# Late tables moved from VectorE to GpSimd and the preparation reordered in a fused tower of token mixing, attention and expert layers

### Which function is being tuned?

```python
A = jnp.exp(A_abslog + 1j * A_phase); dtA = jnp.log(A)          # (64 rows, 64 modes)
Cc = Cc * (A - 1.0) / dtA
K = jnp.einsum('chn,hnl->chl', Cc, jnp.exp(dtA[:, :, None] * t)) # t = 0..1023
h = 2.0 * K.real                                                 # (32, 64, 1024)
h = concat([cls_tok, h], axis=1)                                 # (32, 65, 1024)
# attention over the head entries of each token; softmax over d of the keys
q, k, v = LN(h) @ Wq + bq, LN(h) @ Wk + bk, LN(h) @ Wv + bv      # 32 / 8 / 8 heads of 32
h = h + softmax(einsum('bsdh,bseh->bsde', q, k) / sqrt(32)) @ v
# linear layer plus rank-16 updates of 16 experts
n = LN(h)
h = h + n @ W.T + bias + einsum('ebsr,eor,e->bso', n @ A.T, Bf, coeffs * scales)
```

### What was edited?

- The modes and the gates no longer have three transfers of their own ahead of the weights: they are columns of the constants (`cst`), the first transfer of ScalarE's queue.
- The operations of the late tables leave VectorE. GpSimd does them, in four parts (`late_first`, `late_second`, `late_products`, `late_third`) that stand ahead of `queries(i + 1)` in steps 2, 3, 4, 5 and again 6, 7, 8, 9. ScalarE's and TensorE's shares move to steps 4, 5 and 8, 9.
- In the preparation `mag` and `rest` come behind the sum `ksum`; the ring of query weights has 6 places for 4; the units stand in another order, and with them the lists of all four engines.
- The class row's second variance, and GpSimd's scaling and bias for it, go from the start to step 16.
- In the start, `scores(1)` stands ahead of `cls_attention()` on TensorE, `h_transposed(2, 0)` ahead of `high(13)` on ScalarE, and VectorE does `powers_first(3)` behind the attention of group 1.

Not shown: names of semaphores, arguments of functions and the host's packing of the constants.

```diff
 Z_B, Z_A, Z_V, Z_ALL = 0, 16, 24, 32
-RING = 4
+RING = 6
 HEAD = 32
...
-UNITS = [("w", 0), ("w", 1), ("w", 2), ("w", 3), ("w", 4), ("kv", 3), ("w", 5), ("kv", 2), ("kv", 1), ("w", 6),
+UNITS = [("w", 0), ("w", 1), ("w", 2), ("w", 3), ("w", 4), ("w", 5), ("kv", 3), ("kv", 2), ("kv", 1), ("w", 6),
          ("kv", 0), ("q", 0), ("q", 1), ("w", 7)]
...
 C_OFF = C_POW + Z_ALL
-C_ALL = C_OFF + 1
+C_MODE = C_OFF + 1
+C_GATE = C_MODE + 2 * H
+C_ALL = C_GATE + 4
 ROUND = 1.5 * 2.0 ** 23
...
 def weights():
-    for i in range(2):
-        sp.dma_start(mode[N * i:N * i + N, :, :], modes).then_inc(modes_in, 16)
-    sp.dma_start(gate[:, 0:4], gates).then_inc(gate_in, 16)
     for i in range(4):
...
+def late_first(r):
+    hs = late_heads(r)
+    t, a, p_ = late_turns[:, :, :], late_arg[:, :, :], power(LATE)
+    if r:
+        pool.wait_ge(late_mapped, r)
+    else:
+        pool.wait_ge(bias_summed, 1)
+    tt0(t, wide(t_hi, hs), p_, ALU.mult)
+    link0(g.tensor_scalar(a, t, ROUND, ROUND, ALU.add, ALU.subtract))
+    tt0(t, t, a, ALU.subtract)
+    tt0(a, wide(turn_rest, hs), p_, ALU.mult)
+    tt0(t, t, a, ALU.add)
+def late_second(r):
+    hs = late_heads(r)
+    t, a, p_ = late_turns[:, :, :], late_arg[:, :, :], power(LATE)
+    tt0(t, t, off.unsqueeze(2).to_broadcast([P, LATE, Z_ALL]), ALU.add)
+    link0(g.tensor_scalar(a, t, ROUND, ROUND, ALU.add, ALU.subtract))
+    g.tensor_tensor(a, t, a, ALU.subtract).then_inc(late_args, 1)
+    pool.wait_ge(late_args, r + 1)
+    g.tensor_tensor(t, wide(al, hs), p_, ALU.mult).then_inc(late_mags, 1)
+def late_products(r):
+    hs, a, m = late_heads(r), late_arg[:, :, :], late_turns[:, :, :]
+    pool.wait_ge(late_sines, r + 1)
+    pool.wait_ge(late_exps, r + 1)
+    g.tensor_tensor(tab[:, hs, T_B1:T_B2], a[:, :, Z_B:Z_A], m[:, :, Z_B:Z_A], ALU.mult).then_inc(late_base, 1)
+    g.tensor_tensor(a[:, :, Z_A:], a[:, :, Z_A:], m[:, :, Z_A:], ALU.mult).then_inc(late_base, 1)
...
-def scale_second(n, tok, var, rs):
-    pool.wait_ge(s["var2_ready"], n + 1)
-    link(g.tensor_tensor(rs, var, half[:, :], ALU.pow))
+def scale_second(n, tok):
+    pool.wait_ge(s["var2_ready"], n)
+    link(g.tensor_tensor(rs2, var2, half[:, :], ALU.pow))
     t = tok[:, :, :].rearrange("p k a -> p (k a)")
...
+def cls_scale_second():
+    pool.wait_ge(s["cls_var"], 1)
+    link(g.tensor_tensor(cls_rs2, cls_var2, half[:, :], ALU.pow))
+    t = cls_htok[:, :, :].rearrange("p k a -> p (k a)")
+    g.tensor_tensor(t, t, ffn_bias[:, :], ALU.add).then_inc(s["cls_biased"], 1)
...
     powers_second(3)
-    scale_second(0, cls_htok, cls_var2, cls_rs2)
-    scale_second(1, htok[1], var2, rs2)
+    scale_second(1, htok[1])
...
         scale_first(i + 1)
+    if one_of(i, 2, 6):
+        late_first((i - 2) // 4)
+    if one_of(i, 3, 7):
+        late_second((i - 3) // 4)
+    if one_of(i, 4, 8):
+        late_products((i - 4) // 4)
+    if one_of(i, 5, 9):
+        late_third((i - 5) // 4)
+    if load:
         queries(i + 1)
...
         powers_second(i + 2)
+    if attend and not load:
+        cls_scale_second()
     if attend:
-        scale_second(i, htok[u], var2, rs2)
-    if one_of(i, 4, 6):
-        late_third((i - 4) // 2)
+        scale_second(i, htok[u])
...
 def high(n):
     _, hi, _, bank = unit(n)
-    if UNITS[n] == ("kv", 2):
-        act.wait_ge(wq_summed, K)
+    if UNITS[n][0] == "kv":
+        act.wait_ge(wq_summed, RING if UNITS[n][1] == 3 else K)
     act.wait_ge(unit_done, n + 1)
...
     a_.activation(gate[:, 6:7], ones[:, 0:1], ACT.Exp)
-    act.wait_ge(modes_in, 2 * 16)
+    act.wait_ge(const_in, 16)
     a_.activation(small[:, 6, :], al, ACT.Exp).then_inc(mags_done, 1)
...
     seed(1)
+    seed(2)
+    mean_high(0)
     act.wait_ge(mags_ready, 1)
     a_.activation(mag[:, :, :], mag[:, :, :], ACT.Exp).then_inc(mags_done, 1)
-    seed(2)
     act.wait_ge(z_arg_ready, 1)
     a_.activation(small[:, 7, :], small[:, 7, :], ACT.Sin, scale=TWO_PI).then_inc(sines_done, 1)
-    mean_high(0)
+    high(0)
     act.wait_ge(args_ready, 1)
     a_.activation(arg[:, :, :], arg[:, :, :], ACT.Sin, scale=TWO_PI).then_inc(sines_done, 1)
-    high(0)
     high(1)
...
     seed(5)
+    high(3)
     mean_high(1)
-    high(3)
+    high(4)
     seed(6)
-    high(4)
+    seed(7)
     high(5)
-    seed(7)
+    high(6)
+    high(7)
     act.wait_ge(mapped, 2)
...
     seed(8)
-    high(6)
     mean_high(2)
-    high(7)
     high(8)
...
     keys(1)
+    h_transposed(2, 0)
     high(13)
-    h_transposed(2, 0)
     h_by_token(2, htok[0])
...
         h_by_token(i + 1, htok[1 - u])
+    if one_of(i, 4, 8):
+        late_waves((i - 4) // 4)
+    if one_of(i, 5, 9):
+        late_parts((i - 5) // 4)
     if attend:
         attended_hi(i, u)
-    if one_of(i, 3, 5):
-        late_waves((i - 3) // 2)
-    if one_of(i, 4, 6):
-        late_parts((i - 4) // 2)
     if load:
...
     expert(1)
+    expert(2)
     pe.wait_ge(ksum_ready, 1)
...
     m.then_inc(mean_done, 1)
-    expert(2)
     for n in range(3):
         less_mean(n)
+    whole(3)
     pe.wait_ge(maps_in, 16)
...
     to_parts(2, small[:, 7, :], 512 + H).then_inc(mapped, 1)
-    whole(3)
+    whole(4)
     pe.wait_ge(v_copied, 1)
...
     mm(F[:, 0:512], ones[:, :], kv_sum[:, :], start=True, stop=True).then_inc(mean_done, 1)
-    whole(4)
     whole(5)
+    whole(6)
+    whole(7)
     to_parts(0, tab[:, first, T_B1:T_B2], 0)
...
     to_parts(2, arg[:, :, Z_A:Z_V], 768).then_inc(mapped, 1)
-    whole(6)
+    whole(8)
     pe.wait_ge(parts_copied, 2)
...
     mm(F[:, 512:1024], ones[:, :], q_sum[:, :].unsqueeze(1).to_broadcast([P, 2, GD]), start=True, stop=True).then_inc(mean_done, 1)
-    for n in range(7, PROJECTED):
+    for n in range(9, PROJECTED):
         whole(n)
...
     pe.wait_ge(s["whole_done"], 2)
+    scores(1)
     pe.wait_ge(unit_lo, PROJECTED + 1)
     cls_attention()
-    scores(1)
     queries_keys_hi(2, 0)
...
     pe.wait_ge(late_base, 2 * (r + 1))
-    pe.wait_ge(s["htok_ready"], 2 * r + 5)
+    pe.wait_ge(s["htok_ready"], 4 * r + 6)
     low = late_arg[:, :, Z_V:]
...
     run(second_half(1 - u)[F1_SECOND:]).then_inc(s["f1_done"], 1)
-    if one_of(i, 5, 7):
-        pe.wait_ge(late_copied, 3 * ((i - 3) // 2))
+    if one_of(i, 6, 10):
+        pe.wait_ge(late_copied, 3 * ((i - 2) // 4))
     if load:
...
         queries_keys_hi(i + 1, 1 - u)
-        if one_of(i, 4, 6):
-            late_mapped_by((i - 4) // 2)
+        if one_of(i, 5, 9):
+            late_mapped_by((i - 5) // 4)
         queries_keys_lo(i + 1, 1 - u)
...
-def variance_second(n, tok, var):
-    if later(n):
-        dve.wait_ge(s["h2b_ready"], n)
-    variance(tok, bn[:, 1, :], mv2, var, "var2_ready", n + 1)
+def variance_second(n, tok):
+    if later(n, 2):
+        dve.wait_ge(s["h2b_ready"], n - 1)
+    variance(tok, bn[:, 1, :], mv2, var2, "var2_ready", n)
+def cls_variance_second():
+    variance(cls_htok, bn[:, 1, :], mv2, cls_var2, "cls_var", 1)
 def rows(n, w):
-    dve.wait_ge(s["h2b_ready"], n + 1)
+    dve.wait_ge(s["h2b_ready"], n)
     for half_, (done, name) in enumerate((("f0_done", "y0_done"), ("f1_done", "y_ready"))):
...
-    dve.wait_ge(modes_in, 2 * 16)
+    dve.wait_ge(const_in, 16)
     link0(v.tensor_copy(phr[:, 0, :], ph))
...
-    dve.wait_ge(a_in, 16)
-    v.tensor_reduce(gate[:, 5:6], lora_a[:, 1, :].unsqueeze(1), AX_X, ALU.add).then_inc(lora_summed, 1)
-    dve.wait_ge(gate_in, 16)
-    v.tensor_tensor(gate[:, 0:2], gate[:, 0:2], gate[:, 2:4], ALU.mult).then_inc(gated, 1)
-    dve.wait_ge(gated, 1)
-    dve.wait_ge(lora_summed, 2)
-    v.scalar_tensor_tensor(gate[:, 4:6], gate[:, 4:6], -1.0 / L, gate[:, 0:2], ALU.mult, ALU.mult).then_inc(lora_shift, 1)
-    dve.wait_ge(lora_shift, 1)
-    for q in range(2):
-        v.tensor_scalar(lora_a[:, q, :], lora_a[:, q, :], gate[:, q:q + 1], gate[:, 4 + q:5 + q],
-                        ALU.mult, ALU.add).then_inc(lora_scaled, 1)
-    dve.wait_ge(const_in, 16)
...
+    dve.wait_ge(a_in, 16)
+    v.tensor_reduce(gate[:, 5:6], lora_a[:, 1, :].unsqueeze(1), AX_X, ALU.add).then_inc(lora_summed, 1)
+    v.tensor_tensor(gate[:, 0:2], cst[:, C_GATE:C_GATE + 2], cst[:, C_GATE + 2:C_ALL], ALU.mult).then_inc(gated, 1)
+    dve.wait_ge(gated, 1)
+    dve.wait_ge(lora_summed, 2)
+    v.scalar_tensor_tensor(gate[:, 4:6], gate[:, 4:6], -1.0 / L, gate[:, 0:2], ALU.mult, ALU.mult).then_inc(lora_shift, 1)
+    dve.wait_ge(lora_shift, 1)
+    for q in range(2):
+        v.tensor_scalar(lora_a[:, q, :], lora_a[:, q, :], gate[:, q:q + 1], gate[:, 4 + q:5 + q],
+                        ALU.mult, ALU.add).then_inc(lora_scaled, 1)
     t, a = turns[:, :, :], arg[:, :, :]
-    v.tensor_tensor(mag[:, :, :], wide(al, first), power(HEAD), ALU.mult).then_inc(mags_ready, 1)
     dve.wait_ge(wt_in[0], 16)
...
     tt0(ksum[:, 0, :], ksum[:, 0, :], stage[:, 5, :], ALU.add)
-    tt0(rest[:, :, :], wide(turn_rest, first), power(HEAD), ALU.mult)
     dve.wait_ge(wt_in[3], 16)
...
```

(93 more changed lines are left out.)

### What did one profiled run look like?

One profiled execution on the slowest core, in us unless ns is written; L12 is line 12 of the kernel. 1 busy time (PEld: TensorE's weight loads), 2 busy tenths in 40 slices (PEclk: granted clock), 3 DMA queues, 4 the chain that ended last, 5 costly groups with the idle time before them and its releaser, 6 DMA issues.

```text
span 571.4 us, 11518 instructions
## 1 busy us (share of the span) xinstructions
PE 509.2 (89%) x4610; PEld 463.7 (81%) x4610; DVE 417.9 (73%) x536; ACT 217.0 (38%) x292; POOL 225.4 (39%) x181
## 2 busy tenths in 40 slices
PE   2559769989794999869999999999999999999996
PEld 1124338778694999859999999999999999999996
DVE  5996955186688687978877777777787877776653
ACT  3215742444222272425443425252525334242400
POOL 0265434224435162643537346170716354350302
PEclk9977878999897899979999999999999999999999
DMA  8933200202120112112121212213031212112011
GB/s 333 405 118 110 92 11 5 47 1 47 25 61 0 46 41 49 37 26 58 40 47 38 47 38 47 57 30 64 20 73 32 60 37 46 37 38 56 21 38 47
DMA packets 50314, 34.62 MB, mean 61 GB/s; under 512 B 36033, under 2 KB 44481, under 8 KB 49761
## 3 DMA queue, kind: packets, MB, share of 16 engines
q1 hardware_dynamic: 49584, 31.80, 20.8%
q10 hardware_dynamic: 688, 2.25, 1.1%
HBM read 21.30 MB, written 12.75 MB: 60 GB/s over the span
## 4 chain that ended last, share of the span: by engine, by line
PE 67%; DVE 20%; ACT 5%; DMA 3%; issue 2%; POOL 2%; SPq 0%; DVEq 0%; POOLq 0%; ACTq 0%
PE F L775 24%; PE Q L775 24%; PE T L793 6%; PE T L835 4%; PE HT L802 2%; PE F L871 2%; DVE ksum L1231 1%; ACT KB L574 1%; DVE bn L1070 1%; DVE hw L1183 1%; DMA qkc<-qk_scratch 1%; DMA qk_scratch<-qk 1%; PE F L882 1%; DVE wsum L1227 1%; DMA mode<-in_modes 1%
## 5 line engine op out<-in xcount | busy, mean ns | idle before, releaser
L775 PE MATMUL F<-fh,hh 128*128 128x256 f32 x512 | 104.9, 286 | 0.0
L775 PE MATMUL F<-fl,hh 128*128 128x256 f32 x512 | 102.1, 281 | 0.0
L491 POOL TENSOR_TENSOR QA<-qkc,cst 128x1024 f32<-128x1024 f32 x16 | 37.1, 2316 | 136.4 <-DMA qkc<-qk_scratch 136.4
L775 PE MATMUL Q<-wh,hh 128*128 128x256 f32 x384 | 88.6, 296 | 0.0
L775 PE MATMUL Q<-wl,hh 128*128 128x256 f32 x384 | 82.8, 281 | 0.0
L775 PEld LDWEIGHTS F<-fh,hh 128*128 128x128 f32 x512 | 78.3, 189 | 1.7
L775 PEld LDWEIGHTS F<-fl,hh 128*128 128x128 f32 x512 | 78.6, 189 | 0.0
L622 ACT ACTIVATE hh<-hw 128x512 fp32r<-128x512 f32 x32 | 20.3, 633 | 136.2 <-DVE hw L1183 134.8
L775 PE MATMUL F<-fh,hl 128*128 128x256 f32 x512 | 70.6, 292 | 0.0
L775 PEld LDWEIGHTS F<-fh,hl 128*128 128x128 f32 x512 | 66.0, 195 | 1.1
L775 PEld LDWEIGHTS Q<-wh,hh 128*128 128x128 f32 x384 | 63.3, 189 | 1.1
(11 more groups left out here) (236 smaller groups left out, 885.0 us busy)
## 6 DMA issues: line engine op xcount, KB each, us to landing
out_rows<-E SPq DMA_DIRECT2D x64, 128.0 KB, 2.1
stage<-in_wt SPq DMA_DIRECT2D x4, 1024.0 KB, 12.0
ring<-in_wq SPq DMA_DIRECT2D x8, 512.0 KB, 8.0
qk_scratch<-qk SPq DMA_DIRECT2D x16, 256.0 KB, 3.2
qkc<-qk_scratch SPq DMA_DIRECT2D x16, 256.0 KB, 2.7
wsum<-in_wkv SPq DMA_DIRECT2D x1, 2048.0 KB, 20.0
xc<-in_x SPq DMA_DIRECT2D x32, 64.0 KB, 2.4
lora_a<-in_fa ACTq DMA_DIRECT2D x1, 1024.0 KB, 5.7
```

What stands on the lines that cost most here:

```text
L491: g.tensor_tensor(QA[:, :, :, :], qkc[:, 0, :, :].unsqueeze(2).to_broadcast([P, B, R, D]), mask_q.unsqueeze(1).unsqueeze(3).to_broadcast([ ...
L775: m = mm(dst[:, at:at + 256], take(t, k), a[:, k, cols.start + at:cols.start + at + 256], start=(n == 0 and at == 0), stop=(n == 3 * K - 1 ...
```

### What were the times without the change?

| | us |
|---|---|
| median of 3 runs (lowest to highest) | 574.38 (574.09 to 574.75) |
| the profiled execution, own time | 573.24 |
| its span in the trace | 571.4 |
| TensorE busy with matmuls | 509.2 (89%) |
| VectorE busy | 417.9 (73%) |
| GpSimd busy | 225.4 (39%) |
| ScalarE busy | 217.0 (38%) |
| chain that ended last: TensorE / VectorE / ScalarE / GpSimd | 67% / 20% / 5% / 2% of the span |

### What was predicted before the run?

From step 5 on TensorE was taken as busy for all of a 28.0 us step, which nothing shortens. Gains of 14 + 4 + 6 = 24 us gave 550.4 us, or 551.5 us allowing for new waits; range 544 to 560 us.

### Did it help?

Change in run time: -3.9%.

| | before | after |
|---|---|---|
| median of 4 runs, us | 574.24 (571.84 to 574.75) | 551.26 (549.93 to 551.93) |
| ratio of the times, 95% interval | | 0.9605 (0.9572 to 0.9638) |
| span of the profiled execution, us | 571.4 | 550.1 |
| VectorE's first operation on the modes starts at, us | 7.0 | 6.4 |
| sum of W ready (`ksum`), us | 30.0 | 31.5 |

The kernel became 4% faster. The spans differ by 21.3 us, and steps 2 to 4 alone give 99.81 - 78.53 = 21.3 us. Everything ahead of them gives 0.4 us in sum, everything behind them takes 0.3 us.

A forecast was written before the change was run, and what follows sets the result against it.

The forecast's parts named there:

- 14 us for the late tables: Steps 2 to 4: moving the late tables from VectorE to GpSimd brings back 14 us of the 16.0 us excess.
- 4 us for the start: Start of step 2: TensorE's 4.2 us wait for scores goes as the class row's second variance moves last; 4 us.
- 6 us for the preparation: Preparation: the sum of W comes earlier, cutting TensorE's 8.5 us wait for it; 6 us counted.
- The main cause: Steps 2 to 4: late tables ahead of the scores in VectorE's list made TensorE wait twice, 14.5 us in all.
- a stretch of 28.0 us: From step 5 on: one step at full clock with TensorE busy throughout; steps 2 to 4 exceeded three such by 16.0 us.
- leftover of the irregular start: Steps 2 to 4: part of the 16.0 us stays, as the low clock (0.92) behind the irregular start still costs it.
- what the forecast held back: Steps 2 to 4: the part of 16.0 us not expected back because of the low clock; 14 us counted.
- about 7: Preparation: the full saving on the sum of W, us, of which 6 counted since units still pass VectorE one after another.
- The way to the other side: Eight steps lose 2 us each to GpSimd's late operations, preparation 10 us to the new unit order; 576 us, slower 0.03.

### Why the time came out as forecast, and which terms of the sum did not

The forecast of 551.5 us met the measured 551.26 us by luck: of its three terms (14 us for the late tables, 4 us for the start, 6 us for the preparation) the first was 7 us too small and the other two together, which brought 0.4 us in the trace, nearly 10 us too large.

**The main cause was named rightly:** the late tables left VectorE's list. Before, VectorE did the operations of the late tables at the end of its list for steps 2 and 4, right ahead of the scores for which TensorE then waited 14.5 us in all. On GpSimd they stand where it waits for the queries anyway, and TensorE's wait is 0.3 us. With this part alone, in the otherwise unchanged kernel, the time fell by 3.1% (571.66 to 553.67 us, ratio 0.9691), of 4.0% for the whole change (ratio 0.9605). It is the engine that counts and not the new, wider schedule: with these operations (all but the last part, which GpSimd did before too) on VectorE, spread over the same steps, the changed kernel took 579.29 us, 1.3% more than the kernel before.

**Its size was wrong: 14 us forecast, 21.3 us measured.** Two readings failed. First, the forecast took a stretch of 28.0 us, cut by the clock on the axis, for one full step, and found 16 us too much in steps 2 to 4. Cut from one scores' subtraction to the next, the step in that stretch took 27.6 us, and it held multiplications for the late tables (1.3 us) besides; a step without them takes 26.2 us. Steps 2 to 4 held such multiplications once, so they had 99.8 - 3 x 26.2 - 1.3 = 20 us too much. (1.3 of the 21.3 us are these multiplications, which went to step 5. Step 5 did not get longer by them, 27.5 us for 28.1, since before it had begun with the end of a wait and a low clock. From the scores of group 2 to those of the last group the gain is 391.8 - 370.8 = 21.0 us.) Second, the forecast held the low clock of these steps (0.92) for a leftover of the irregular start that would stay. For the most part it followed the waits themselves. Stretches of the kernel before, with TensorE's busy time and its granted clock (the first number behind the comma and the last but two), show it:

```profile
160.00:175.00 15.00, 15.00 (x183) 14.57 (x182) 13.36 (x19) 6.26 (x10) 6.33 (x5) 1.00 0.22 45
175.00:184.00 9.00, 1.10 (x10) 0.92 (x9) 8.68 (x7) 0.11 (x1) 4.00 (x2) 0.76 0.00 0
184.00:200.00 16.00, 16.00 (x160) 14.89 (x161) 9.85 (x13) 4.05 (x4) 2.58 (x2) 0.81 0.17 41
200.00:215.00 15.00, 14.64 (x117) 14.14 (x117) 12.62 (x16) 11.01 (x15) 9.08 (x6) 1.00 0.18 39
```

TensorE had the full 2.4 GHz until it stood idle for 8 of 9 us. In the 16 us of unbroken work behind that the mean is 0.81: cut finer, it is 0.50, or 1.2 GHz, from 184 to 189 us, 0.52 in the next and 1.00 from 190 us on. Behind the second wait it is 0.50 from 248 to 251 us. So the 21.0 us are 15.5 us of idle time (TensorE was idle for 16.8 us of the 391.8 before, for 1.3 us of the 370.8 now) and 5.5 us less for the same work at a higher clock (375.0 us busy before, 369.5 us now).

The leftover of the start was real, but small: with the late tables alone moved and the start as before, the first of the three steps took 28.3 us at 0.94, 2.3 us more than the next two, which ran at 1.00. That is about what the forecast held back. In the whole change most of it went too, as the wait at the end of the start fell from 4.2 to 0.8 us: the stretch of 391.8 us took 372.0 us with the late tables alone moved and 370.8 us with the whole change.

**The start: 4 us forecast for the class row.** Moving its second variance out was worth more than that, as undoing it showed: 5.4 us between the scores of group 1 and those of group 2, and 2.4 us in the step behind, where the clock had fallen to 0.89. By the time the changed kernel with only this undone took 1.6% of 571.66 us more (ratio 0.9763 for 0.9605), 9 us. But the same stretch fell only from 25.35 to 22.27 us between before and after, 3.1 us, so 2.3 us were lost again in it. Most of that is the clock. From 124 to 130 us, right behind the scores of group 1, the changed kernel was granted 0.74, where the kernel before had 1.00; sixteen multiplications there took 3.70 us and not 2.25, and VectorE waited 1.52 us for them. With the same start, but the weights' transfers issued only when the constants had landed, the clock there was 1.00 and the stretch took 20.7 us, 4.6 us less than before. Why the clock fell in the one and not in the other the traces do not show: TensorE stood idle for 2.4 us ahead of these multiplications in both. VectorE's product for group 3, moved behind the attention, took 2.90 us (1.23 before) while GpSimd worked on its query product, and 2.80 us with the weights later; it costs time in both, and no run put it back alone.

**The preparation: 6 us forecast, 2.7 us lost** (the scores of group 1 came at 124.0 us, before at 121.4 us). This step had the wrong sign. The forecast gave the sum of W the time of the modes' transfer (2 us), of the two operations moved behind it (1.2 us each) and of two additions that would escape GpSimd's summing (1 us each), which makes 6.4 us and not the "about 7" that it names. It did not ask what the three small transfers had held back: the 4 MB of W. Without them SyncE issued W at 0.73 us and not at 2.63 us, side by side with ScalarE's constants and the experts' first factor. The constants landed at 6.4 us (before: 3.1 us), the factor at 13.6 us, and VectorE, which had never waited for it, stood for 3.5 us. The sum of W ended at 31.5 us, 1.5 us later than before, and met GpSimd's sum of the key and value weights just as before; the two operations moved behind it met that sum too and took 2.3 us each. The Trainium skill, "DMA: Bandwidth & Descriptors", section "Issuing engines are not separate DMA queues", says that transfers begun by different engines run on the same 16 DMA engines and interleave; the trace agrees, since the factor's transfer went from 5.7 to 12.45 us with nothing changed in its own queue but 66 KB more of constants ahead of it; the second factor went from 9.6 to 17.5 us.

One added wait, which lets SyncE issue the weights only when the constants have landed, settled it. The factor landed 5.0 us after its issue, the sum of W was ready at 23.4 us, and the time was 543.57 us, ratio 0.9513 for the change's 0.9605. The scores of step 2 came at 137.2 us in that run, 146.3 us in the changed kernel and 146.7 us before. So 9.5 us could be had from preparation and start together (4.8 us up to the scores of group 1, 4.6 us from there to those of group 2), close to the forecast's 6 + 4 us, and 9.1 of them were lost with the early issue of the weights. These are times of the traces; by the ratios, which leave out the difference between the sessions, the wait is worth 5.3 us, give or take 2.4. The new order of the units was not tried alone.

**The way to the other side** (GpSimd's late operations slow VectorE's and delay the queries of eight steps) did not come about. In the changed kernel GpSimd did 6.6 us of late work in step 2 and 5.3 us in step 3; one subtraction of VectorE took 1.90 us for 1.23 in step 2, and all of VectorE's operations in step 3 had their usual lengths. VectorE then still had 1.0 to 1.6 us to spare ahead of the scores, and TensorE did not wait. The Trainium skill, "SBUF — State Buffer", section "Who interferes with whom", says that a VectorE instruction with two inputs in SBUF contends with a GpSimd instruction that reads SBUF. The trace agrees where both work at once (additions of W of 2.2 us for 1.2 us while GpSimd summed); in the steps such meetings were few, and what they cost lay in VectorE's slack.

### What carries over to other kernels?

Measure a periodic stage from one occurrence of an operation to its next, and compare a disturbed period with an undisturbed one that holds the same work: the excess counts the wait and the slow clock behind it together, where the list of waits showed 14.5 of the 21 us. When a small transfer is taken out of the head of a queue, ask what it had held back: here a large load issued 2 us sooner more than doubled the landing time of the smaller one that the first operations needed (5.7 to 12.45 us). Work is free on the engine that waits at that place in its list, not on any engine with a low share of busy time; VectorE was busy 73% overall and had 1.0 to 1.6 us to spare at the end of a step.

### What did the runs show of the hardware that was not expected?

- Behind a wait of 7.9 us TensorE worked at half clock for 6 us, behind one of 6.6 us for 3.5 us, and then at 1.00. Where such waits were put in or taken away, the time moved by 1.4 to 1.6 times the wait: 14.2 us of waits less gave 21.0 us from the scores of group 2 to those of the last group; 19 us more, with the late tables spread over VectorE's steps, cost 29.5 us of that stretch; 5.7 us more, with the class row's variance back, cost 7.8 us of the start and step 2. Not every wait did this: with a wait of 2.4 us at the same place of the start, the clock fell to 0.74 in the changed kernel and stayed at 1.00 with the weights' transfers later.
- With 6 MB of loads issued 2.5 us later the whole kernel took 0.92% less of the kernel before (5.3 us; 8.6 us by the spans, which are of two sessions): the experts' first factor landed 5.0 and not 12.45 us after its issue, and three later additions of W took 1.0 us less each, since they no longer met GpSimd.
- VectorE's additions and products of 128x512 took 0.69 to 2.76 us. Two operations on the same tiles took 0.69 us and, 3.5 us later, beside a GpSimd product of 128x1024, 2.28 us; that GpSimd is the reason was read from the traces, and no run took it away.
